# Reads of a turned mask behind the query rows, guesses spread between projections, statistics taken with each sum

**Trace summary.** The page is one execution under the profiler, slowest core; times in us unless marked ns, Lnnn a source line. Parts: engine busy times, 40 slices in busy tenths (PEclk is TensorE's granted clock), DMA queues, the critical chain, the costliest instruction groups (busy, mean ns, idle before and its releaser), DMA issues.

```text
span 935.7 us, 14461 instructions
## 1 busy us (share of the span) xinstructions
PE 773.8 (83%) x4592; PEld 368.1 (39%) x4592; DVE 753.0 (80%) x1806; ACT 552.6 (59%) x725; POOL 266.6 (28%) x191
## 2 busy tenths in 40 slices
PE   6389989999999899998998960399998002999998
PEld 4163353353443534535334220144444001555554
DVE  7467868789787797897878579499999888788885
ACT  3955437535554375354541662378776667888884
POOL 1302357184463562745626170000000000000000
PEclk9889999999999999999999985599999555999999
DMA  9994104221232042311321207266760003479992
GB/s 285 328 379 128 42 21 128 57 81 51 50 120 46 18 131 50 106 34 43 120 50 37 90 29 166 53 278 264 311 261 8 1 0 154 164 255 361 358 360 102
DMA packets 89640, 129.16 MB, mean 138 GB/s; under 512 B 41933, under 2 KB 61261, under 8 KB 84481
## 3 DMA queue, kind: packets, MB, share of 16 engines
q1 hardware_dynamic: 84896, 113.61, 37.4%
q10 hardware_dynamic: 4705, 15.07, 4.3%
HBM read 65.39 MB, written 47.45 MB: 121 GB/s over the span
## 4 chain that ended last, share of the span: by engine, by line
PE 54%; DVE 27%; issue 7%; ACT 7%; SPq 3%; DMA 2%; DVEq 0%; ACTq 0%; POOL 0%; POOLq 0%
PE quad L1800 12%; DVE mid L1332 10%; PE quad L1593 5%; DVE m_max L1043 5%; PE quad L1487 5%; DVE piece L1360 4%; PE quad L1567 3%; PE quad L1562 3%; PE quad L1790 3%; ACT qst L698 3%; PE quad L1559 3%; PE quad L1571 3%; PE quad L1547 3%; PE quad L1538 3%; SPq L384 3%
## 5 line engine op out<-in xcount | busy, mean ns | idle before, releaser
L674 ACT ACTIVATE wmix<-quad 128x512 f32<-128x512 f32 x160 | 82.5, 632 | 137.6 <-PE quad L1547 137.0
L1800 PE MATMUL quad<-wmix,piece 128*128 128x512 bf16 x512 | 116.1, 380 | 0.0
L1740 PE MATMUL quad<-wmix,stage 128*128 128x512 bf16 x512 | 113.9, 384 | 1.3 <-ACT stage L824 1.3
L1043 DVE TENSOR_REDUCE m_max<-quad 128x8 f32<-128x1240 f32 x64 | 89.7, 1447 | 24.5 <-PE quad L1522 24.5
L546 POOL TENSOR_TENSOR stage<-late,stage 128x512 f16<-128x512 f32 x32 | 45.8, 1432 | 155.5 <-DVE stage L1066 155.5
L1487 PE MATMUL quad<-wmix,stage 128*128 128x512 f16 x384 | 88.6, 385 | 1.3 <-DVE m_max L1043 1.3
L1517 PE MATMUL quad<-mask_b,mats 128*128 128x310 bf16 x256 | 47.2, 308 | 34.9 <-issue 14.4
L1593 PE MATMUL quad<-stage,wmix 128*128 128x512 f16 x336 | 75.0, 379 | 0.0
L1740 PEld LDWEIGHTS quad<-wmix,stage 128*128 (+1 forms) x512 | 50.3, 99 | 61.6 <-issue 4.2
L898 ACT COPY piece<-quad 128x2048 bf16<-128x2048 bf16 x32 | 59.7, 1865 | 19.6 <-PE quad L1790 19.3
L1800 PEld LDWEIGHTS quad<-wmix,piece 128*128 128x128 bf16 x512 | 49.0, 98 | 53.5 <-issue 0.7
(11 more groups left out here) (257 smaller groups left out, 1603.4 us busy)
## 6 DMA issues: line engine op xcount, KB each, us to landing
stage<-z_spill SPq DMA_DIRECT2D x24, 1024.0 KB, 7.3
z_spill<-qst SPq DMA_DIRECT2D x24, 512.0 KB, 2.9
z_spill<-piece SPq DMA_DIRECT2D x18, 512.0 KB, 2.6
xs<-in_w ACTq DMA_DIRECT2D x8, 1024.0 KB, 8.9
piece<-in_w SPq DMA_DIRECT2D x16, 512.0 KB, 5.4
x_spill<-xs SPq DMA_DIRECT2D x8, 1024.0 KB, 3.9
qst<-x_spill SPq DMA_DIRECT2D x32, 256.0 KB, 7.5
out<-qst SPq DMA_DIRECT2D x32, 256.0 KB, 6.9
```

What stands on the lines that cost most here:

```text
L674: nc.scalar.activation(PT[:, c % 2, i, :], bank[i], ACT.Exp, scale=SCALE)\
L1043: nc.vector.tensor_reduce(m_maxv[:, t, :, 2 * cp:2 * cp + 2], src.rearrange("p i (c m) -> p i c m", c=2), AX, ALU.max)\
L1740: last = mm(dst[:, n * GW:(n + 1) * GW], hqT[:, k, bass.ds(P * t, P)], w1T[:, k, j * P:(j + per_bank) * P], start=k == 0, stop=k == CC - 1)
L1800: last = mm(bank[4 + k % 4], q2T[:, k % 2, j, :], w2T[:, j, :], start=j == 0, stop=j == JT - 1)
```

**Starting point.**

| | us |
|---|---|
| median of 3 runs | 934.02 (932.35 to 937.89) |
| profiled execution, its own time | 937.47 |
| its span in the profile | 935.7 |
| TensorE busy | 773.8 (83%) |
| VectorE busy | 753.0 (80%) |
| ScalarE busy | 552.6 (59%) |
| GpSimd busy | 266.6 (28%) |

**Computes.**

```python
def _quant_act_int8(x):
    amax = jnp.maximum(jnp.quantile(jnp.abs(x), 1.0 - 0.005), 1e-5)
    s = 127 / amax
    return jnp.clip(jnp.round(x * s), -128, 127) / s

def attention(x, context, mask):          # x (2, 2048, 512), context (2, 154, 512), 16 heads of 32
    q, k, v = heads(x @ Wq), *heads(context @ Wkv)
    attn = jnp.where(mask, -big, q @ k.T * 32 ** -0.5)
    return softmax_with_extra_zero(attn) @ v @ Wproj + bproj

x = x + attention(layernorm(x), ctx, mask)
h = layernorm(x) * ln_g + ln_b
out = x + quant(gelu(quant(h) @ ternary(w1).T)) @ ternary(w2).T
```

**Modification.** Three edits. The store of a group's mask and its turned reads become two functions; for group 0 the reads now follow the query rows and three loads. Of the 11 guesses, 2 instead of 4 stand ahead of the last group's first projection, and one still follows each of the next three, so that 6 instead of 4 follow the last one. VectorE takes the statistics of each of the last group's first three tiles right behind that tile's sum; the fourth follows its own sum as before.

```diff
-            def transpose_mask(g, first=False):
+            def store_mask(g):
                 sp.wait_ge(S["pool_mask"], g + 1)
                 rows = mask_dram[bass.ds(GW * g, GW), :]
                 sp.dma_start(rows.rearrange("(t p) m -> p t m", p=P), mask_bv).then_inc(S["st_mask"], 16)
+
+            def transpose_mask(g, first=False):
+                rows = mask_dram[bass.ds(GW * g, GW), :]
                 sp.wait_ge(S["st_mask"], 16 * (g + 1))
...
-            transpose_mask(0, first=True)
+            store_mask(0)
             stack_q_first()
             load_x0(2)
             sp.dma_start(wp_raw, wproj.rearrange("(k p) n -> p k n", p=P)).then_inc(S["ld_wp"], 16)
             load_x0(3)
+            transpose_mask(0, first=True)
             stack_max(0)
...
+            store_mask(1)
             transpose_mask(1)
...
-            def h_stats(ch, g):
-                for t in range(GT):
-                    last = nc.vector.bn_stats(bn6b[:, 6 * t:6 * t + 6],
-                                              xs[:, bass.ds(GT * g + t, 1), :].rearrange("p a c -> p (a c)"))
+            def h_tile_stats(g, t):
+                return nc.vector.bn_stats(bn6b[:, 6 * t:6 * t + 6],
+                                          xs[:, bass.ds(GT * g + t, 1), :].rearrange("p a c -> p (a c)"))
+            def h_stats(ch, g, done=0):
+                for t in range(done, GT):
+                    last = h_tile_stats(g, t)
...
-                x1_sum(g, 0)
-                x1_sum(g, 1)
+                for t in range(2):
+                    x1_sum(g, t)
+                    if last:
+                        dve.wait_ge(S["dve_x1"], GT * g + t + 1)
+                        h_tile_stats(g, t)
...
             x1_sum(GROUPS - 1, 2)
+            dve.wait_ge(S["dve_x1"], TILES - 1)
+            h_tile_stats(GROUPS - 1, 2)
             x1_sum(GROUPS - 1, 3)
             dve.wait_ge(S["dve_x1"], TILES)
-            h_stats(ch, GROUPS - 1)
+            h_stats(ch, GROUPS - 1, GT - 1)
...
                 weigh_chunk(g, b, 3)
                 if last:
-                    guess(0, 4)
+                    guess(0, 2)
...
                 project(g, 0)
                 if last:
-                    guess(4, 5)
+                    guess(2, 3)
                 project(g, 1)
                 if last:
-                    guess(5, 6)
+                    guess(3, 4)
...
             project(GROUPS - 1, 2)
-            guess(6, 7)
+            guess(4, 5)
             project(GROUPS - 1, 3)
-            guess(7, GUESSES)
+            guess(5, GUESSES)
```

More of the change, by code:

```diff
@@ L444, in _ @@
                 load_piece(g)
+                store_mask(g + 1)
                 transpose_mask(g + 1)
```

**Outcome.** The kernel now needs 0.69% less time.

| | before | after |
|---|---|---|
| median of 7 launches, us | 937.91 (932.35 to 939.44) | 930.53 (928.86 to 932.06) |
| profiled execution, its own time | 937.47 | 932.06 |
| its span | 935.7 | 930.2 |

The ratio is 0.9931, with a 95% interval from 0.9908 to 0.9955: the kernel became faster, by 4.2 to 8.6 us of 937.91. That is the ratio of the means (930.54 and 937.03 us); the medians give 0.9921. The 930.53 us lie just outside the range of 919.5 to 930. Four further launches moved the median of before from 934.02 to 937.91 us; against that the saving is 7.4 us, where 10 were forecast.

A forecast was written before the change was run, and what follows sets the result against it. TensorE's wait for query rows at the start and the last group's end lie on the chain that ends last. Savings of 7.5 + 2.5 = 10 us off 934.0 give 924.0 us, range 919.5 to 930.

The forecast's parts named there:

- the sync queue's order at the start: Start: with the mask's reads behind group 0's query rows, TensorE starts 7.8 to 9.8 us sooner; 7.5 us counted.
- this term: Start: first eight query-row copies issued by about 31.9 us instead of about 41.6 us; 7.5 us counted as kept.
- near 37 us, or near 39 us behind the mask's store: Start: when the first eight query-row copies land, the later time if they queue behind the store landing at about 33.9 us.
- 2.5 us were counted: Last group's end: 1.6 us from earlier projections plus 1.85 us from statistics, possibly capped, counted as 2.5 us.
- The projections did start when their operand was ready: Last group's end: projections start after the fourth guess at 545.66 us, operand ready at 544.06 us; 1.6 us to gain.
- Three statistics, counted at 1.85 us: Last group's end: three of four statistics, 2.47 us together, move into waits for projections, saving 1.85 us.
- The cap that the forecast named, the spill of the sums: Last group's end: the spill must land before the tiles are overwritten, which may limit the gain; 2.5 us counted.
- The rival that the forecast named: Three earlier 1 MB loads crowd ScalarE's weight loads, values come over 10 us late, kernel ends at 937 us; slower 0.04.

**Why the prediction was right on the cause and too high in its sum.**

**The main cause is the sync queue's order at the start; that part of the forecast held.** With the mask's reads moved behind the query rows alone, the kernel took 931.87 us against 937.5 us, ratio 0.9959 (0.9941 to 0.9977). With the changed guesses and statistics alone it took 936.35 us, ratio 0.9986 (0.9965 to 1.0007), which can't be told from no change. The whole change gave 0.9931 (0.9908 to 0.9955).

**What the reads cost was not what the forecast thought.** It counted the first eight copies of query rows as issued 9.7 us later than need be, from 36.49 us, and took that delay, less some, as a saving of 7.5 us. The step that failed is this term: it was read from one launch of 937.47 us and taken off a median of 934.02 us, as if every launch lost it, and the order alone lowered the median by 5.6 us. Of the 6.5 us by which the forecast of 924.0 missed 930.53 us, 3.9 us are that base, which seven launches put at 937.91 us, and 2.6 us the sum, 10 us counted against 7.4 measured. For the profiled launch itself the term was near: counted from the first query matmul, the scores came 7.63 us sooner with the change. But the times of the kernel before fall into two sets: of one series of 23 launches 7 took under 934.3 us and, by their times, had little of it to lose, and 16 took over 936 us (in another series of 23, three lay in between). What parts the sets, for the most part, is a race. The first half of the rows races a weight load of 1 MB that ScalarE issues at about 40.15 us. In the profile of before the eighth copy is issued at about 41.6 us, behind the load, and TensorE starts at 46.77 us, 5.2 us later; the six copies issued ahead of the load landed after 2.1 us (median), the ten behind it after 6.1 us. In another launch with the same order of the queue, where only the last group's end was changed, the eighth copy was out at about 40.3 us and TensorE started at 41.75 us, 1.4 us later; that launch took 932.87 us.

**The race is shown from both sides.** With the load held until the rows had landed, and nothing else changed, the median was 933.75 us against 937.29 us, ratio 0.9973 (0.9957 to 0.9990), and 10 of 12 launches took less than 934.5 us, where 16 of 23 of before took over 936 us. With one more read, 1.28 us of issue, ahead of the rows, 11 of 12 launches took over 936 us, and the median was 937.75 us. So of the 5.6 us by which the queue's order alone lowered the median, some 3.5 us (937.29 - 933.75) come from not meeting the load, and the rest, about 2 us, from issuing the copies earlier; this split of medians is an estimate (the means give 2.6 of 4.6 us). Three launches out of the 24 of these two kernels lie on the wrong side, and nothing here says why. TensorE's clock alone does not make the two sets: the profiled launches of 937.47 and 932.87 us show the same mean granted clock, 0.927 of full speed. Most of the long launches show a lower one (0.921 to 0.925) than the short ones (0.925 to 0.928), and what that adds to their time was not separated.

**Issued 8.2 us earlier, the rows do not land 8.2 us earlier.** The forecast had them land 5.1 us behind their issue, near 37 us, or near 39 us behind the mask's store. In the profile after the change the eighth copy is out near 34 us and the scores start at 40.91 us. Its first query matmul came 1.77 us later than in the profile of before, so that 39.1 us answers to the forecast: its second figure, but not for its reason. The copies now share the DMA engines with the first four weight loads, the last of which lands at 38.95 us (the engines' share was 1.03 from 36 to 39 us and 0.74 in the next 3 us). That these loads are what keeps the rows late is argued from that share; no run took them away. The profile names ScalarE's own copies of rows as the releaser, but those of the first half were done at 33.9 us; what was left to wait for was the landing. The store is not the main part: with it moved behind the rows as well, the scores began, in one launch, 16.60 us behind the first query matmul, against 17.33 us. The Trainium skill, in "DMA: Bandwidth & Descriptors", section "Issuing engines are not separate DMA queues", says that DMAs from the scalar and the sync engine run on the same 16 DMA engines and interleave. The trace of before agrees: the 32 KB copies issued ahead of ScalarE's load took 1.8 to 3.2 us to land, and those behind it 4.6 to 7.5 us.

**The end of the last group gave 1.5 us in the traces where 2.5 us were counted.** The projections did start when their operand was ready, and that gave all of it: counted from the first guess, the last sum came 1.79 us earlier. Three statistics, counted at 1.85 us, did move ahead of the last sum, but gave nothing: from the end of that sum to the first scaled tile 5.45 us passed instead of 5.14. For the chain behind the statistics came to run beside GpSimd's last subtraction (551.40 us, 4.06 us long): VectorE's operation on 128x4 numbers took 2.25 us in place of 0.17 us, and ended 0.03 us behind it. With the subtraction cut into four, three successive small operations took 0.45, 1.08 and 1.07 us and nothing was won. The trace of before held this price already: behind an earlier group's sums, at 145.11 us, four such operations beside GpSimd's additions of 1.25 us each took 0.71, 1.20, 1.20 and 1.20 us instead of 0.17 or 0.16. The cap that the forecast named, the spill of the sums, was not the one that showed.

The Trainium skill, in "SBUF — State Buffer", section "Who interferes with whom", says that VectorE and GpSimd share a pair of SBUF ports; that a VectorE `tensor_scalar` can enter a two-port mode, in which whoever issues first has the pair for its whole instruction and the other is blocked; and that a VectorE instruction with two inputs in SBUF contends with a GpSimd instruction that reads SBUF. The trace agrees beside GpSimd's subtraction, with 2.25 us for a `tensor_scalar` and 1.07 us, about a quarter of the subtraction, for a `tensor_tensor`; in which mode the `tensor_scalar` ran no row shows. For two inputs it does not agree beside every GpSimd instruction: in the trace of before one of VectorE's two operations that scale a 128x512 tile, with two inputs in SBUF, took 0.75 us at 549.77 us in the middle of a GpSimd `tensor_scalar`, as long as with GpSimd idle, and 1.52 us at 543.09 us beside a GpSimd `tensor_tensor`. The statistics were not slowed: before, four of them took 2.47 us at 559.11 us, more than half of that beside the subtraction, and four took 2.47 us at 8.38 us, with GpSimd idle.

**The rest lies between launches.** Beside the later first query matmul there are two such differences. Of the 5.86 us by which the first scores came earlier, 1 us was gone when the third group began (181.44 against 186.28 us): in the profile after TensorE worked at half the clock from 119.2 to 122.6 us (0.50), in that of before at the full clock from 119.2 to 130 us (1.00). The launch with the old queue and the changed end shows such a stretch too (0.50 from 120.0 to 123.4 us). And TensorE's clock rose later in the last stage. Windows of 2 us of before (width, then each engine's busy us with its count, then the granted clock, DMA share and GB/s):

```profile
789.00:791.00 2.00, 1.45 (x15) 1.48 (x15) 1.97 (x3) 0.88 (x1) 0.00 (x0) 0.50 1.02 430
...
793.00:795.00 2.00, 2.00 (x17) 1.64 (x15) 1.97 (x2) 2.00 (x2) 0.00 (x0) 0.50 1.04 438
795.00:797.00 2.00, 2.00 (x9) 0.84 (x8) 0.74 (x2) 2.00 (x3) 0.00 (x0) 0.89 0.95 398
```

and of after:

```profile
782.00:784.00 2.00, 1.43 (x14) 1.46 (x15) 1.97 (x3) 0.91 (x1) 0.00 (x0) 0.50 1.02 430
...
788.00:790.00 2.00, 2.00 (x6) 0.69 (x5) 0.77 (x2) 2.00 (x3) 0.00 (x0) 0.50 0.95 399
790.00:792.00 2.00, 2.00 (x7) 0.71 (x6) 0.00 (x0) 1.90 (x1) 0.00 (x0) 0.60 0.96 363
```

In both the stage starts at half the clock (1.2 GHz), at 789.55 and at 782.58 us; a mean of 0.89 over 795 to 797 us puts the rise to full near 795.4 us, 5.9 us into the stage, and a mean of 0.60 over 790 to 792 us puts it near 791.6 us, 9.0 us into it. TensorE did the same work in the same order in both, 32 transposes and then matmuls; at the rise it had loaded the weights of 4 of these in before and of 11 in after. From that start to the start of the last output tile the profile of before took 142.9 us and the one of after 144.4 us. With the order alone the stage also took 144.4 us, and so it did with the old queue and the changed end; with the whole change and the subtraction in four it took 142.8 us. So this belongs to the launch and not to the change.

The rival that the forecast named, that the earlier loads starve ScalarE's sums of the weights and hold up the values, did not come: ScalarE's four waits for weight loads grew to 1.6 us at most, and it then still waited 2.12 us for TensorE's values.

**What to carry to other kernels.**

When a short copy and a long load are issued within a us or two of each other on different queues, one profile shows one outcome of a race; look at the spread of the launches before taking a duration off their median. A wait inside an in-order queue costs what the DMAs behind it meet when they finally go, not only its own length. Work pulled forward on VectorE can land beside a long GpSimd instruction: where it lands has to be read as well as what it leaves, and an earlier stretch of the same trace can show what such a meeting costs.

**What was not expected of the hardware.**

A delay of 1.25 us in issuing eight copies of 32 KB moved the start of the work that needs them by 5 us (41.75 against 46.77 us), since 1 MB from the other queue came ahead of the last two of them. Issuing a turned read took 1.2 us in a free queue (33.92 us, before) but 7.06 and 9.68 us behind three loads of 1 MB, and the two landed after 23.3 us (median): the queue seems to have been held by its own backlog, which no run tested. It cost nothing here, since TensorE began to use the turned mask, at 72.9 us, without a wait.
